# Batch attention written out without hardware loops, with k expanded first, q and x kept by group, and the residual added in PSUM

## The diff under test

The three hardware loops are written out. TensorE's order in a turn becomes: scores and values of g+1, weighing of g-1, transposes of g. VectorE takes the maximum of g+1, normalizes g and copies out the result of g-1, which ScalarE did. q is written in group order when it leaves PSUM, and GpSimd puts x in group order in the prologue. k is projected ahead of q, and VectorE and ScalarE each expand half of it, then copy half of q. In the epilogue, the residual (with its bias) enters PSUM through a matmul with the identity, the statistics are read from PSUM, ScalarE scales, and VectorE copies the transposes out.

```diff
-        qt = sb("q_t", [P, BATCH, SEQ])
+        qt = sb("q_t", [P, NPG, BATCH, PG])
+        xg = sb("x_by_group", [P, NPG, BATCH, PG])
         km = sb("k_t", [P, MH, BATCH, SEQ])
         kb = sb("k_bias", [P, MH])
         ot = sb("o_t", [P, BATCH, SEQ])
-        xg = sb("x_group", [P, 2, P])
-        qg = sb("q_group", [P, 2, P])
...
-        def pe_step(pe, g, r, last=False):
-            if not last:
-                pe_scores(pe, g + 1, 1 - r)
-            if not (isinstance(g, int) and g == 0):
-                pe_turn(pe, g - 1, 1 - r)
-                pe_v(pe, g - 1, 1 - r)
-            if not (isinstance(g, int) and g <= 1):
-                pe_pv(pe, g - 2, r)
...
-        def dve_step(dve, g, r, last):
-            if not last:
-                dve_max(dve, g + 1, 1 - r)
-            dve_norm(dve, g, r)
...
+                for g in range(GROUPS):
+                    nc.tensor.matmul(ps[:, KB + g, :], w.m_k[:], m.xt[:, 2 * g:2 * g + 2, PAD:], start=True,
+                                     stop=True).then_inc(k["kp"], 1)
+                for g in range(GROUPS):
+                    nc.tensor.matmul(ps[:, QB + g, :], w.m_q[:], m.xt[:, 2 * g:2 * g + 2, PAD:], start=True,
+                                     stop=True).then_inc(k["qp"], 1)
+                pe.wait_ge(k["ke"], GROUPS)
+                pe.wait_ge(k["qe"], GROUPS)
+                pe.wait_ge(k["xc"], GROUPS)
+                scores(0)
+                values(0)
+                for g in range(NPG):
+                    if g + 1 < NPG:
+                        scores(g + 1)
+                        values(g + 1)
+                    if g:
+                        weigh(g - 1)
+                    turn(g)
+                weigh(NPG - 1)
+                pe.wait_ge(k["oe"], NPG)
+                pe.wait_ge(k["ve"], NPG)
+                pe.wait_ge(k["ex"], NPG)
+                pe.wait_ge(k["rs"], 1)
+                for g in range(GROUPS):
+                    nc.tensor.matmul(ps[:, g, :], m.ident[:], y[:, g * GT:(g + 1) * GT, :], start=True, stop=False,
+                                     skip_group_check=True)
+                    for t in range(g * GT, (g + 1) * GT):
+                        ins = nc.tensor.matmul(ps[:, g, (t % GT) * P:(t % GT + 1) * P],
+                                               ot[:, t // 2, (t % 2) * P:(t % 2 + 1) * P], w.m_o[:], start=False,
+                                               stop=True, skip_group_check=True)
+                    ins.then_inc(k["pr"], 1)
...
+                def normalize(g):
+                    r = g % 2
+                    dve.wait_ge(k["ex"], g + 1)
+                    nc.vector.reciprocal(rec[:, r, :], sums[:, r, :]).then_inc(k["rc"], 1)
+                    dve.wait_ge(k["rc"], g + 1)
+                    nc.vector.tensor_tensor(pr[:, r], pr[:, r], rec[:, r, :].rearrange("p (h a) -> p h a", a=1)
+                                            .to_broadcast([P, MH, P]), ALU.mult).then_inc(k["nr"], 1)
+
+                def take_out(g):
+                    r = g % 2
+                    dve.wait_ge(k["pv"], g + 1)
+                    nc.vector.tensor_scalar(ot[:, :, g * PG:(g + 1) * PG], ps[:, OT + r, 0:P]
+                                            .rearrange("p (b t) -> p b t", b=BATCH), w.m_bqkv[:, 2:3], None, ALU.add)\
+                        .then_inc(k["oe"], 1)
+
+                def turned(g):
+                    dve.wait_ge(k["yt"], g + 1)
+                    nc.vector.tensor_scalar(m.xt[:, 2 * g:2 * g + 2, PAD:], ps[:, 4 + g, :].rearrange("p (b t) -> p b t", b=2),
+                                            w.m_gb[:, 0:1], w.m_gb[:, 1:2], ALU.mult, ALU.add)
...
+                expand(0)
+                expand(2)
+                for g in range(2):
+                    dve.wait_ge(k["qp"], g + 1)
+                    nc.vector.tensor_scalar(qt[:, :, 2 * g:2 * g + 2, :].rearrange("p n b t -> p b n t"),
+                                            ps[:, QB + g, :].rearrange("p (b n t) -> p b n t", b=2, n=NPG),
+                                            w.m_bqkv[:, 0:1], None, ALU.add).then_inc(k["qe"], 1)
+                maximum(0)
+                for g in range(NPG):
+                    if g + 1 < NPG:
+                        maximum(g + 1)
+                    normalize(g)
+                    if g:
+                        take_out(g - 1)
+                take_out(NPG - 1)
                 for g in range(GROUPS):
                     dve.wait_ge(k["pr"], g + 1)
-                    yg = y[:, g * GT:(g + 1) * GT, :].rearrange("p t d -> p (t d)")
-                    nc.vector.tensor_tensor(yg, yg, ps[:, g, :], ALU.add).then_inc(k["r1"], 1)
-                    dve.wait_ge(k["r1"], g + 1)
-                    group_stats(nc, dve, m, y, g, k["st"])
+                    group_stats(nc, dve, m, normed, g, k["st"])
                     if g:
-                        group_scale(nc, dve, m, y, g - 1, k["pw"], k["nn"])
-                group_scale(nc, dve, m, y, GROUPS - 1, k["pw"], k["nn"])
+                        turned(g - 1)
+                turned(GROUPS - 1)
 
...
+                expand(1)
+                expand(3)
+                for g in range(2, GROUPS):
+                    act.wait_ge(k["qp"], g + 1)
+                    nc.scalar.activation(qt[:, :, 2 * g:2 * g + 2, :].rearrange("p n b t -> p b n t"),
+                                         ps[:, QB + g, :].rearrange("p (b n t) -> p b n t", b=2, n=NPG),
+                                         ACT.Identity, bias=w.m_bqkv[:, 0:1]).then_inc(k["qe"], 1)
+                exponent(0)
+                for g in range(NPG):
+                    copy_values(g)
+                    if g + 1 < NPG:
+                        exponent(g + 1)
+                    copy_turned(g)
+                for g in range(GROUPS):
+                    act.wait_ge(k["sh"], g + 1)
+                    for t in range(g * GT, (g + 1) * GT):
+                        ins = nc.scalar.activation(y[:, t, :], normed[:, t, :], ACT.Identity, scale=m.rstd[:, t:t + 1],
+                                                   bias=m.shift[:, t:t + 1])
+                    ins.then_inc(k["nn"], 1)
 
...
+                for g in range(GROUPS):
+                    nc.gpsimd.tensor_copy(xg[:, :, 2 * g:2 * g + 2, :].rearrange("p n b t -> p b n t"),
+                                          m.xt[:, 2 * g:2 * g + 2, PAD:].rearrange("p b (n t) -> p b n t", n=NPG))\
+                        .then_inc(k["xc"], 1)
...
+                    group_shift(nc, pool, m, g, k["pw"], k["sh"])
```

More of the change, by code:

```diff
@@ L1505, in batch_attention @@
         y = m.xn
-        k = sems(nc, own, "qp qe kb qc xc sc vp ve mx nb ex rc nr tp tc pv oe pr r1 st pw nn yt rs gb", f"{name}_")
+        k = sems(nc, own, "qp kp qe ke kb xc sc vp ve mx nb ex rc nr tp tc pv oe pr st pw sh nn yt rs", f"{name}_")
         ps = m.ps
         SC, VB, PT, OT = 0, 2, 4, 6
[L1510 to L1515, removed]
-            if not (isinstance(g, int) and g <= 1):
-                pool.wait_ge(k["sc"], g - 1)
-            nc.gpsimd.tensor_copy(qg[:, r, :].rearrange("p (b t) -> p b t", b=BATCH), cols(qt, g)).then_inc(k["qc"], 1)
@@ L1520, in pool_x @@
[L1520 to L1557, removed]
@@ L1589, in act_exp @@
[L1589 to L1627, removed]
+        KB, QB = 0, 4
+        normed = ps[:, 0:GROUPS, :].rearrange("p g (c d) -> p (g c) d", c=GT)
         with nc.Block() as block:
@@ L1635, in _ @@
             def _(pe):
[L1636 to L1659, removed]
+                def scores(g):
+                    r = g % 2
+                    if g >= 2:
+                        pe.wait_ge(k["ex"], g - 1)
+                    nc.tensor.matmul(ps[:, SC + r, :], m.identb[:], w.m_mask[:].rearrange("p (a c) -> p a c", a=1)
+                                     .to_broadcast([P, MH, P]), start=True, stop=False, skip_group_check=True)
+                    nc.tensor.matmul(ps[:, SC + r, :], qt[:, g].rearrange("p b t -> p (b t)"),
+                                     km[:, :, :, g * PG:(g + 1) * PG], start=False, stop=True,
+                                     skip_group_check=True).then_inc(k["sc"], 1)
@@ new lines, in values, with turn @@
+                def values(g):
+                    r = g % 2
+                    if g >= 2:
+                        pe.wait_ge(k["ve"], g - 1)
+                    nc.tensor.matmul(ps[:, VB + r, 0:P], xg[:, g].rearrange("p b t -> p (b t)"), w.m_v[:], start=True,
+                                     stop=True).then_inc(k["vp"], 1)
+                def turn(g):
+                    r = g % 2
+                    pe.wait_ge(k["nr"], g + 1)
+                    if g >= 2:
+                        pe.wait_ge(k["tc"], g - 1)
+                    for h in range(MH):
+                        ins = nc.tensor.transpose(ps[:, PT + r, h * P:(h + 1) * P], pr[:, r, h, :], m.ident[:])
+                    ins.then_inc(k["tp"], 1)
@@ new lines, in weigh @@
```

(130 more changed lines are left out.)

## What the kernel has to compute

```python
def _mha(x, Wqkv, bqkv, Wo, bo):          # S = 256 is read as the batch axis here
    S, B, _ = x.shape                     # called with (8, 256, 128): attention over axis 0
    hd = D // H                           # 128 // 4
    qkv = x @ Wqkv.T + bqkv
    q, k, v = jnp.split(qkv, 3, axis=-1)
    ...
    scores = jnp.einsum('bhqd,bhkd->bhqk', q, k) * (1.0 / np.sqrt(hd))
    att = jax.nn.softmax(scores, axis=-1)
    o = jnp.einsum('bhqk,bhkd->bhqd', att, v)
    ...
    return o @ Wo.T + bo
y = _layer_norm(x + _mha(x, Wqkv, bqkv, Wo, bo), g1, be1)
z = _layer_norm(y + _moe(y, Wg, W1, b1, W2, b2), g2, be2)
```

## Baseline

| | before |
|---|---|
| time, median of 3 runs | 1402.63 us (1401.42 to 1405.14) |
| profiled execution: its own time | 1401.88 us |
| profiled execution: span | 1400.0 us |
| TensorE busy (matmul) | 961.0 us, 69% |
| VectorE busy | 751.3 us, 54% |
| ScalarE busy | 511.0 us, 37% |
| GpSimd busy | 475.2 us, 34% |
| mean granted TensorE clock | 0.861 of full speed |

### Profiler output for the unedited kernel

The page is one execution under the profiler, slowest core; times in us unless marked ns, Lnnn a source line. Parts: engine busy times, 40 slices in busy tenths (PEclk is TensorE's granted clock), DMA queues, the critical chain, the costliest instruction groups (busy, mean ns, idle before and its releaser), DMA issues. The chain is left out here.

```text
span 1400.0 us, 17946 instructions
## 1 busy us (share of the span) xinstructions
PE 961.0 (69%) x5922; PEld 573.0 (41%) x5922; DVE 751.3 (54%) x1532; ACT 511.0 (37%) x1008; POOL 475.2 (34%) x429
## 2 busy tenths in 40 slices
PE   2866686666596487588886772693578896674494
PEld 1322232222354345344553341691355564342492
DVE  4299946999303512677662663235546553465134
ACT  3333324332233433045565751122034445681120
POOL 3046631666203312844201134352712101132452
PEclk9989997999798688589997986797579998896697
DMA  5132003210260000533411102401533410000202
GB/s 195 31 136 75 0 0 122 75 45 1 70 171 1 1 0 1 145 82 82 115 37 46 76 0 64 112 28 34 136 84 90 110 42 2 0 0 8 74 28 70
DMA packets 74137, 83.63 MB, mean 60 GB/s; under 512 B 5088, under 2 KB 64968, under 8 KB 71368
## 3 DMA queue, kind: packets, MB, share of 16 engines
q1 hardware_dynamic: 71560, 77.45, 19.5%
q0 software_dynamic: 2496, 5.13, 1.1%
HBM read 60.08 MB, written 22.06 MB: 59 GB/s over the span
## 5 line engine op out<-in xcount | busy, mean ns | idle before, releaser
L1261 DVE TENSOR_REDUCE at_max<-psum 128x4 f32<-128x1024 f32 (+1 forms) x128 | 147.1, 1162 | 111.9 <-PE psum L1082 111.8
L429 POOL TENSOR_TENSOR h_state<-h_state,c_rows 128x1024 f32<-128x1024 f32 x64 | 150.5, 2352 | 163.5 <-DVE h_state L485 163.5
L288 POOL TENSOR_TENSOR ln_rstd<-ln_var_eps,minus_half 128x4 f32<-128x4 f32 x52 | 53.1, 1022 | 371.0 <-DVE ln_var_eps L281 287.7
L536 PE MATMUL psum<-h_state,ident 128*128 128x512 f32 x256 | 130.5, 635 | 68.0 <-POOL h_state L429 68.0
L1362 ACT ACTIVATE at_e<-psum 128x1024 f32<-128x1024 f32 (+1 forms) x128 | 122.8, 960 | 110.5 <-PE psum L1109 109.8
L485 DVE TENSOR_TENSOR_SCAN h_state<-psum,h_state 128x1024 f32<-128x1024 f32 x64 | 146.6, 2290 | 7.0 <-ACT psum L653 0.5
L653 ACT ACTIVATE psum<-delta,pack_early 128x1020 f32<-128x1020 f32 x64 | 71.4, 1115 | 154.1 <-DVE h_state L485 153.6
L536 PEld LDWEIGHTS psum<-h_state,ident 128*128 128x128 f32 x256 | 44.9, 195 | 144.3 <-POOL h_state L429 106.8
L355 PE MATMUL psum<-ident,x_norm 128*128 128x128 f32 x112 | 31.2, 434 | 86.7 <-ACT x_norm L310 86.7
L1082 PE MATMUL psum<-at_k_stack,at_q_stack 96*128 96x256 bf16 (+1 forms) x512 | 85.5, 286 | 5.5 <-DMA at_k_stack<-at_k_parts 5.5
L1109 PE MATMUL psum<-at_q_stack,at_k_stack 128*128 128x256 bf16 (+1 forms) x512 | 82.1, 273 | 7.1 <-DVE at_max L1261 7.1
(11 more groups left out here) (288 smaller groups left out, 1977.9 us busy)
## 6 DMA issues: line engine op xcount, KB each, us to landing
c_rows<-c_rows_scratch SPq DMA_DIRECT2D x32, 512.0 KB, 3.9
at_k_parts<-at_qk_parts SPq DMA_DIRECT2D x48, 192.0 KB, 6.9
at_q_stack<-at_q_parts SPq DMA_DIRECT2D x48, 192.0 KB
at_k_stack<-at_k_parts SPq DMA_DIRECT2D x16, 576.0 KB
toeplitz<-kernel_scratch SPq DMA_DIRECT2D x8, 1024.0 KB, 11.0
e_w<-in_m_w_dram SPq DMA_DIRECT2D x2, 2048.0 KB, 9.6
at_q_parts<-at_qk_parts SPq DMA_DIRECT2D x16, 192.0 KB, 4.0
sorted_in<-e_zeros SPq DMA_DIRECT2D x2, 1483.5 KB, 10.0
```

The costliest lines, as they stand in the source:

```text
L288: nc.gpsimd.tensor_tensor(m.rstd[:, tiles], m.ve[:, tiles], m.mhalf[:, tiles], ALU.pow).then_inc(power, 1)
L429: nc.gpsimd.tensor_tensor(hs[:, unit % SLOTS, :], hs[:, unit % SLOTS, :], cs[:, row % ROWS_AHEAD, :], ALU.mult).then_inc(s["ss_hc"], 1)
L536: ins = nc.tensor.matmul(ps[:, 4 + 2 * c + q, :], m.ident[:], hs[:, unit % SLOTS, q * BANK:(q + 1) * BANK], start=False, stop=False, skip_ ...
L1261: nc.vector.tensor_reduce(mx[:, i, GS * j:GS * j + GS], slot_heads(("sq", s, i))[:, :, 0:key_end[i]], AX.X, ALU.max).then_inc(k["mx"], 1)
```

## On the chip

| | before | after |
|---|---|---|
| time, median of 4 runs | 1402.26 us (1401.42 to 1405.14) | 1414.65 us (1413.44 to 1417.37) |
| profiled execution: its own time | 1401.88 us | 1415.1 us |
| profiled execution: span | 1400.0 us | 1413.2 us |

What follows compares the result with a forecast made beforehand. The prediction took the loop over 16 groups, run in each of two batch attentions, as the bound. Loop +10.5, prologue -3.5 and epilogue +1.7 gave about +8.7 us a layer, +17.4 for both: 1420 us, range 1408 to 1433.

Steps and rivals of the forecast that it cites:

- The ring: Group loop: each group pays the whole chain between engines, 3.64 us instead of 2.59, so 14.7 us more a layer.
- The hand-overs and transposes: Group loop: the transposes, 0.60 in the row, and hand-overs add about 0.65 us to each group's 3.64.
- The drain: End of the group loop: weighing one group behind instead of two, values already done, gives back about 4 us a layer.
- The prologue: Before the loop: with k first, both engines start about 767 and end near 775.5, so -3.5 us a layer.
- The epilogue: After the loop: residual matmuls (about 3.5 us of TensorE work) and VectorE's queue order make 17.3 us 19, so +1.7.
- The sum: Whole layer: loop net +10.5, before it -3.5, after it +1.7, about +8.7 us; +17.4 for both layers.
- The way to the other side: Group loop: if the ring overlapped, ScalarE's remaining 2.05 us a group sets the pace, about 1375 us; faster by over 0.3%: 0.09.

## Review

### Why the prediction came out right in total, and where one step failed

The main cause of the 12.4 us: in the changed kernel every group pays a full ring through the engines. TensorE transposes group g before it opens the scores of g+2; the transposes need g normalized; VectorE normalizes g only behind the maximum of g+1; and that needs the scores of g+1. The trace shows 3.53 us for a group, with each link of this ring starting where the last ended, against 2.59 before. With the scores opened one group earlier and nothing else altered, a group took 2.33 us and the kernel 1378.11 instead of 1414.65 us. TensorE's matmuls went by the written order in all these traces: transposes that wait 1.22 us for VectorE hold back scores that wait for nothing. "MATMULs start and complete in program order", says the Trainium skill (PSUM — Partial Sum Buffer, Engine vs sequencer instructions); by that rule, the trace agrees.

**The ring: right, slightly too long.** The forecast was 3.64 us a group and 14.7 us more for a layer. Measured were 3.53 us, and 12.9 more between the first and the last mask matmul of a layer (38.10 to 51.01). The hand-overs and transposes, put at 0.65, take 0.54 to 0.55: from the product's end at 806.72 to the next mask matmul at 807.27.

**The drain: this step failed.** The drain is the time from a layer's last mask matmul to the end of its last output copy. The forecast said that "a shorter drain (weighing one group behind instead of two, the values already done) gives back about 4". The size held, since the drain fell from 12.50 to 7.61 us in the first layer, but that was luck: the reason was wrong, and the order gives back little or nothing. In the kernel before, GpSimd's bias add of 4.50 us fell beside the normalizing product of the second last group and held it for 4.88 us instead of 0.69. The change moves that add to the prologue. With this move alone the kernel before took 1392.1 instead of 1399.78 us, and its drain 7.35 us. In the second layer, where TensorE had its higher clock in both drains, the drain took 7.35 us with the add moved and 6.92 in the changed kernel, which leaves 0.4 us for the order and all else that differs.

So the ring costs more than the comparison shows. From the first mask matmul to the last output copy of a layer, the kernel before with only the add moved takes 45.47 us, and the changed kernel 58.62, 13.15 us more; against the kernel before as it was (50.60 us) the moved add hides 5.1 of them, of which 4.2 are the product itself. The kernel before showed the sign: its products had a mean of 953 ns in the first layer, where the single row that the forecast took its price from said 0.69 us.

Why the product was held: in the traces it is the product, with both inputs in SBUF, that the add holds up, while each of VectorE's expansions of k, which read PSUM, took 0.80 us both beside the add (in the changed kernel) and without it. It goes the other way too: in the kernel before, a GpSimd copy that started at 1245.25, 0.03 us behind a product, took 0.82 us, where the median of such copies is 0.30. The Trainium skill (SBUF — State Buffer, Who interferes with whom) says that an instruction of VectorE with two SBUF inputs contends with one of GpSimd that reads SBUF, and that the loser "fully blocks" while the other holds the shared ports for its whole instruction. By that rule, the trace agrees: 4.88 us beside an add of 4.50, ending 0.55 us after it.

**The prologue: right.** Forecast -3.5 us for a layer, measured -4.06 and -3.90. VectorE began to expand k 2.2 us after the first projection, where it was 8.3 before.

**The epilogue: right in size, and one of its two causes shown.** Forecast +1.7, measured +1.72 and +2.43. That VectorE's queue holds the statistics of the third group behind a copy that waits was shown by putting the statistics first: in the second layer the epilogue went from 18.83 to 15.33 us, and the kernel from 1414.65 to 1405.59 us. What the residual matmuls cost, the other cause that the forecast named, no run shows: they stayed in every variant of the changed kernel, and with the statistics first the epilogue was shorter with them than that of the kernel before (16.46 us). The granted clock adds some noise here: the first projected group took 3.58 us in one execution and 1.85 in another.

**The sum.** 8.7 us were forecast for a layer; the trace has 5.68 and 5.86. In the first layer these are the ring at +12.9, the drain at -4.9, the prologue at -4.1 and the epilogue at +1.7. The ring, 1.8 shorter than forecast, makes most of the difference, the earlier prologue about 0.5 and the drain about 0.7 (14.7 less "about 4" is about 10.7; the forecast carried 10.5). In the second layer the drain was 5.6 shorter and the epilogue 2.4 longer. The way to the other side, about 1375 us if the ring overlapped, came near what the kernel took with the ring opened, 1378.11 us, though a group then took 2.33 us and not the 2.05 that it was priced with.

### What to carry to other kernels

When work is laid out over several engines in groups, write down each engine's order and follow it round: if a chain of waits comes back to the engine that it left, within one group, each group pays the sum of all links, however idle the engines are (here 3.53 us for a group, with TensorE's matmuls busy for 37.83 of 58.62 us). Open the first link one group earlier, ahead of the operation that waits (here 36.5 us from one moved call). Two more of the same kind: work that is ready must not stand in a queue behind work that waits, and a long operation of GpSimd, like this add of 4.50 us, belongs where VectorE reads PSUM, not beside products whose inputs lie in SBUF.

### What the runs showed of the hardware

TensorE kept its clock in the ring: the granted clock was 0.98 of full speed over the loop of after, nearly all of it at the higher of the two levels (1.2 and 2.4 GHz), though its matmuls were busy for only 37.83 of 58.62 us and it stood idle for 1.22 us in each group. In the kernel before, it was 0.90 over a loop with 40.24 us busy of 50.60; from 818.00 to 830.11, the stretch with the single gap of 4.70 us, it was 0.72, and the four transposes behind that gap took 1.12 us where they take 0.60 at the full clock earlier in the same loop (818.70). So the one long gap went with a lower clock, and the many short ones of the ring did not. But a long gap is not the only thing that a fall follows: in the changed kernel the clock was 0.50 from 830 to 836, with no gap longer than 1.22 us in the ring before it, while with the statistics put first, behind the same ring, it stayed at full speed there. What decides it is not shown.
